# First node tiles normalised during the preparation, and a projection with x two macros ahead and edge counting one macro later

### What does this kernel compute?

```python
xn = _layernorm(x)                                   # 6250 x 512, float32
feat_v = xn @ W_val + b_val
el = einsum((xn @ W_src + b_src).reshape(N, 8, 64), attn_l)   # 8 numbers a node
er = einsum((xn @ W_dst + b_dst).reshape(N, 8, 64), attn_r)
e = leaky(el[src] + er[dst])
a = exp(e - segment_max(e, dst)[dst]); a = a / segment_sum(a, dst)[dst]
rst = segment_sum(feat_v[src] * a, dst)
x = x + rst + linear_attention(xn)
x = x + experts(_layernorm(x))
```

### What was edited?

The seven x tiles of macro 0 are loaded and normalised in `prep_weights`. The destinations are loaded there too, and `er_edge` is cleared, and `Wk` and `Wv` loaded, at the start of the projection. In the projection the tile of macro m+2 is loaded as soon as its buffer has been transposed in macro m; counting and placing of macro m run during macro m instead of m-1, searching and fetching for m+1 during m as before. `er` gets its own double buffer `ev`. The loop over the middle macros is written out, and separate semaphores replace the one counter of VectorE's steps. The core of the diff:

```diff
 prep_weights, sync
+            for j in range(TM):
+                sp.dma_start(C["xs"][:, 0, j, :], x_rows[j]).then_inc(x_loaded[j], 16)
             sp.dma_start(wsrc[:, :, :], dram["W_src"]...).then_inc(loaded, 16)
...
+            for a, name in enumerate(("dst", "dst_before")):
+                for hf in range(2):
+                    sp.dma_start(C["ints"][:, a, hf, :], dram[name]...).then_inc(ints_loaded, 16)
...
-            for w in ("wk", "wv"):
-                sp.dma_start(C[w][:, :, :], ...).then_inc(wv_loaded, 16)
 prep_weights, vector (before the wait for the weights)
+            for j in range(TM):
+                dve.wait_ge(x_loaded[j], 16)
+                nc.vector.bn_stats(st[:, j, :], C["xs"][:, 0, j, :]).then_inc(measured, 1)
...
+            for j in range(TM):
+                nc.vector.tensor_scalar(C["xs"][:, 0, j, :], C["xs"][:, 0, j, :], C["mom"][:, 0, j, 0:1], C["mom"][:, 0, j, 1:2],
+                                        ALU.subtract, ALU.mult).then_inc(normed, 1)
             dve.wait_ge(loaded, 6 * 16)
 project_nodes, sync
-            def macro(m, q, u, more=True):
-                if more:
-                    load(*next_of(m, q, u))
+            def macro(m, q, u, more=True, far=True):
                 sp.dma_start(acc_macros[m], bc(blank[:, :].unsqueeze(1), [P, TM, AW])).then_inc(blanked, 16)
                 for j in range(TM):
...
                     sp.dma_start(dram["xnT"][n], xT[:, j, :, :]).then_inc(t_stored[j], 16)
+                    if far:
+                        load(m + 2, q, j)
...
-            load(0, 0, 0)
-            sp.wait_ge(blanks, 2)
+            for j in range(TM):
+                load(1, 1, j)
+            sp.wait_ge(blanks, 3)
+            sp.dma_start(dram["er_edge"]..., bc(nil[:, :].unsqueeze(1), ...)).then_inc(cleared, 16)
+            for w in ("wk", "wv"):
+                sp.dma_start(C[w][:, :, :], ...).then_inc(w_loaded, 16)
 project_nodes, gpsimd
                 if more:
-                    look(m + 1)
-                pool.wait_ge(v, m * PLACED + PLACED)
+                    look(m + 1, 1 - q)
+                if not later(m):
+                    pool.wait_ge(cleared, 16)
+                pool.wait_ge(placed, m * PLACED + PLACED)
                 for j in range(TM):
                     pool.wait_ge(biased, m * TM + j + 1 + 2)
                     pool.indirect_dma_start(out=dram["er_edge"], ...
-                                            in_=vr[:, j, 1, VH - H:VH], ...).then_inc(e_stored[j], 16)
+                                            in_=ev[:, q, j, :], ...).then_inc(e_stored[q][j], 16)
 project_nodes, scalar (behind the copy of tile j)
-                    if more and 1 <= j <= 4:
-                        if j == 1:
-                            act.wait_ge(v, m * PLACED + PLACED)
-                        for i in range((j - 1) * TM // 4, j * TM // 4):
-                            count_edges(m + 1, i)
-                if more:
-                    root(m + 1, 1 - q)
+                    if j == shift and later(m):          # shift: 2 in macro 0, else 0
+                        act.wait_ge(placed, m * PLACED)
+                    for i in range(2 * (j - shift), min(TM, 2 * (j - shift) + 2)):
+                        if i >= 0:
+                            count_edges(m, i)
+                    if more and j == 4:
+                        root(m + 1, 1 - q)
-            for j in range(TM):
-                count_edges(0, j)
-            over_macros(act, macro, more=False)
+            whole_macros(macro)
 project_nodes, vector
+            MEASURES, SEARCHES = (0, 1, 3, 5, 7), (0, 2, 3, 5, 7)
...
-                    if more and 1 <= j < TM - 3:
-                        for i in range((j - 1) * TM // (TM - 4), j * TM // (TM - 4)):
+                    if more and j < 4:
+                        for i in range(MEASURES[j], MEASURES[j + 1]):
                             measure(*next_of(m, q, u), i)
-                    if more and j == TM - 3:
+                    if more and j == 4:
                         factors(m + 1, 1 - q)
-                    if more and j == TM - 2:
-                        place(m + 1, 1 - q)
-                        search(m + 2, 0, TM // 2)
-                    if more and j == TM - 1:
-                        search(m + 2, TM // 2, TM)
+                    if j == (5 if later(m) else 6):
+                        place(m, q)
...
+                    nc.vector.tensor_tensor(ev[:, q, j, :], pV[s][1][:, VH - H:VH], C["vbias"][:, 2 * VH - H:2 * VH], ALU.add)
                     nc.vector.tensor_tensor(vr[:, j, 0, :], pV[s][0][:, 0:VH], C["vbias"][:, 0:VH], ALU.add)
-                    nc.vector.tensor_tensor(vr[:, j, 1, :], pV[s][1][:, 0:VH], ...).then_inc(biased, 1)
+                    nc.vector.tensor_tensor(vr[:, j, 1, 0:VH - H], pV[s][1][:, 0:VH - H], ...).then_inc(biased, 1)
+                    if more and j < 4:
+                        search(m + 1, 1 - q, SEARCHES[j], SEARCHES[j + 1])
-            search(0)
-            for j in range(TM):
-                measure(0, 0, 0, j)
-            factors(0, 0)
-            norm(0, 0, 0)
-            norm(0, 0, 1)
-            place(0, 0)
-            search(1)
-            over_macros(dve, macro, more=False)
+            search(0, 0)
+            whole_macros(macro)
 prep_edges
-            sp.dma_start(ints[:, a, hf, :], ...).then_inc(loaded, 16)
-            sp.dma_start(dram["er_edge"]..., bc(nil[:, :].unsqueeze(1), ...)).then_inc(blanked, 16)
...
-            dve.wait_ge(loaded, 64)
```

More of the change, by code:

```diff
@@ L146, in prep_weights @@
         prod = fixed(ctx, nc, "pw_prod", [P, 2, D])
+        st = fixed(ctx, nc, "pw_st", [P, TM, 6])
+        x_loaded = sems(ctx, nc, "pw", " ".join(f"x{j}" for j in range(TM)))
+        ints_loaded, measured, averaged, raised, rooted, turned_over, normed = sems(
+            ctx, nc, "pw", "ints measured averaged raised rooted turnedover normed")
         loaded, wv_loaded, zeroed, const, mult, folded, paired, om_cleared, om_loaded, om_scaled = sems(
@@ L197, in _ @@
             nc.vector.memset(C["pair"][HF:P, HF:P], 1.0).then_inc(paired, 1)
+            for j in range(TM):
+                dve.wait_ge(x_loaded[j], 16)
+                nc.vector.bn_stats(st[:, j, :], C["xs"][:, 0, j, :]).then_inc(measured, 1)
+            dve.wait_ge(measured, TM)
+            for j in range(TM):
+                last = nc.vector.bn_aggr(C["mom"][:, 0, j, :], st[:, j, :])
+            last.then_inc(averaged, 1)
+            dve.wait_ge(averaged, 1)
+            nc.vector.tensor_scalar(C["mom"][:, 0, :, 1], C["mom"][:, 0, :, 1], LN_EPS, None, ALU.add).then_inc(raised, 1)
+            dve.wait_ge(rooted, 1)
+            nc.vector.reciprocal(C["mom"][:, 0, :, 1], C["mom"][:, 0, :, 1]).then_inc(turned_over, 1)
+            dve.wait_ge(turned_over, 1)
+            for j in range(TM):
+                nc.vector.tensor_scalar(C["xs"][:, 0, j, :], C["xs"][:, 0, j, :], C["mom"][:, 0, j, 0:1], C["mom"][:, 0, j, 1:2],
+                                        ALU.subtract, ALU.mult).then_inc(normed, 1)
             dve.wait_ge(loaded, 6 * 16)
@@ L221, in _ @@
             dve.wait_ge(paired, 2)
+            dve.wait_ge(normed, TM)
+        @block.scalar
+        def _(act):
+            act.wait_ge(raised, 1)
+            nc.scalar.activation(C["mom"][:, 0, :, 1], C["mom"][:, 0, :, 1], ACT.Sqrt).then_inc(rooted, 1)
 def project_nodes(nc, C, dram):
     with Stage(nc) as ctx:
-        xs = fixed(ctx, nc, "pn_x", [P, 2, TM, D])
+        xs, mom = C["xs"], C["mom"]
         st = fixed(ctx, nc, "pn_st", [P, TM, 6])
-        mom = fixed(ctx, nc, "pn_mom", [P, 2, TM, 2])
         xT = fixed(ctx, nc, "pn_xT", [P, TM, KC, P])
@@ L239, in project_nodes @@
         row = fixed(ctx, nc, "pn_row", [P, TM, GE])
-        gi = fixed(ctx, nc, "pn_gi", [P, TM], I32)
-        below = fixed(ctx, nc, "pn_below", [P, 2, TM])
-        group = fixed(ctx, nc, "pn_group", [P, TM])
+        gi = fixed(ctx, nc, "pn_gi", [P, 2, TM], I32)
+        below = fixed(ctx, nc, "pn_below", [P, 2, 2, TM])
+        group = fixed(ctx, nc, "pn_group", [P, 2, TM])
+        ev = fixed(ctx, nc, "pn_ev", [P, 2, TM, H])
+        nil = fixed(ctx, nc, "pn_nil", [P, EB])
         count = fixed(ctx, nc, "pn_count", [P, 2, TM])
@@ L253, in project_nodes @@
         v_stored = sems(ctx, nc, "pn", " ".join(f"vs{j}" for j in range(TM)))
-        e_stored = sems(ctx, nc, "pn", " ".join(f"es{j}" for j in range(TM)))
+        e_stored = [sems(ctx, nc, "pn", " ".join(f"es{q}{j}" for j in range(TM))) for q in range(2)]
         fetched = sems(ctx, nc, "pn", " ".join(f"fe{j}" for j in range(TM)))
-        (blanks, blanked, numbered, searched, measured, v, rooted, counted, normed, turned, kept, projected, biased, passed, passed_p,
-         passed_v, edged, w_high) = sems(ctx, nc, "pn", "blanks blanked numbered searched measured v rooted counted normed turned kept projected biased "
```

(137 more changed lines are left out.)

43 lines of the change are left out of this document (22 added, 21 removed).

### What did one profiled run look like?

How to read it: one execution, slowest core, us unless ns; L and a number is a source line. 1 busy time by engine, 2 the same in 40 slices (tenths; PEclk the granted TensorE clock), 3 DMA queues, 4 the chain that set the end, 5 groups by cost and what they waited for, 6 DMA issues and landing times. The chain is left out here.

```text
span 2798.0 us, 37387 instructions
## 1 busy us (share of the span) xinstructions
PE 2384.3 (85%) x11976; PEld 1861.3 (67%) x11976; DVE 1750.5 (63%) x3247; ACT 994.8 (36%) x1922; POOL 1186.6 (42%) x1145
## 2 busy tenths in 40 slices
PE   0888559999998998899989996999999838888887
PEld 0676436666666666666668885787777726666665
DVE  5565348787878778777833233678887724545453
ACT  1433111222222222121223332544444327666665
POOL 1333277777777777777400000002222224444434
PEclk9999879999999999999999998999999959999999
DMA  7677478888888888888544533234444447777776
GB/s 262 213 253 247 157 235 262 257 266 256 258 252 258 248 253 257 259 251 253 171 146 162 161 130 125 76 118 171 158 171 157 159 147 163 151 165 152 154 146 104
DMA packets 243814, 544.64 MB, mean 195 GB/s; under 512 B 47087, under 2 KB 54383, under 8 KB 243636
## 3 DMA queue, kind: packets, MB, share of 16 engines
q0 software_dynamic: 103312, 316.04, 41.3%
q1 hardware_dynamic: 140324, 226.40, 24.1%
HBM read 351.22 MB, written 191.25 MB: 194 GB/s over the span
## 5 line engine op out<-in xcount | busy, mean ns | idle before, releaser
L779 POOL DMA_INDIRECT ea_rows<-vtab,ea_ix x784 | 759.2, 968 | 267.2 <-issue 226.3
L1078 PE MATMUL ea_pn<-ea_rows,ea_hot 128*97 128x264 f32 x1568 | 497.8, 400 | 80.3 <-DVE ea_rows L853 74.6
L1079 PE MATMUL ea_px<-ea_rows,ea_hot 128*97 128x264 f32 x1568 | 489.5, 395 | 0.0
L853 DVE TENSOR_TENSOR ea_rows<-ea_rows,ea_pb 128x2048 f32<-128x2048 f32 x196 | 445.9, 2275 | 1.7
L1078 PEld LDWEIGHTS ea_pn<-ea_rows,ea_hot 128*97 128x97 f32 x1568 | 253.3, 168 | 180.7 <-DVE ea_rows L853 97.1
L2243 POOL DMA_INDIRECT out_dram<-ex_y,ex_to x128 | 210.9, 1648 | 304.0 <-DVE ex_y L2344 275.2
L1079 PEld LDWEIGHTS ea_px<-ea_rows,ea_hot 128*97 128x97 f32 x1568 | 264.1, 168 | 97.6 <-issue 8.8
L975 ACT ACTIVATE ea_sums<-ea_pn 97x264 f32<-97x264 f32 x196 | 76.1, 388 | 664.0 <-PE ea_px L1079 664.0
L1776 POOL DMA_INDIRECT xe<-qr_x,qr_at x98 | 98.7, 1007 | 445.5 <-DVE qr_at L2016 418.0
L514 PE MATMUL pn_pV<-c_wval,pn_xT 128*128 128x264 f32 x784 | 199.7, 412 | 33.5 <-ACT pn_xT L357 33.5
L2377 PE MATMUL ex_ph<-ex_xTs,ex_w1s 128*128 128x512 f32 x768 | 194.5, 403 | 15.7 <-DVE ex_y L2344 14.2
(11 more groups left out here) (347 smaller groups left out, 4011.4 us busy)
## 6 DMA issues: line engine op xcount, KB each, us to landing
acc<-ea_sums SPq DMA_DIRECT2D x196, 198.0 KB
xe<-ks_blank POOLq DMA_DIRECT2D x8, 4144.0 KB
ex_x<-xe SPq DMA_DIRECT2D x32, 1036.0 KB
acc<-pn_blank SPq DMA_DIRECT2D x7, 1848.0 KB
qr_ac<-acc SPq DMA_DIRECT2D x49, 264.0 KB
vtab<-pn_v SPq DMA_DIRECT2D x49, 260.0 KB, 3.5
pn_x<-in_x SPq DMA_DIRECT2D x49, 256.0 KB, 6.9
xnT<-pn_xT SPq DMA_DIRECT2D x49, 256.0 KB, 2.1
```

Of the source, the lines that this page charges most:

```text
L779: pool.indirect_dma_start(out=rows[:, q, t, 0:VW], out_offset=None, in_=dram["vtab"], in_offset=bass.IndirectOffsetOnAxis(ap=ix[:, q, t:t ...
L853: nc.vector.tensor_tensor(part, part, bc(weight.unsqueeze(3), [P, GT, H, HF]), ALU.mult).then_inc(scaled, 1)
L1078: nc.tensor.matmul(pn[g % 2][0:WR + 1, 0:VH], hot[:, g % 2, s, :], rows[:, q, t, 0:VH], start=(s == 0), stop=(s == GT - 1))
L1079: last = nc.tensor.matmul(px[g % 2][0:WR + 1, 0:VH], hot[:, g % 2, s, :], rows[:, q, t, VH:AW], start=(s == 0), stop=(s == GT - 1))
```

### What were the times without the change?

| | before |
|---|---|
| median of 3 runs | 2798.48 us (2791.52 to 2802.03) |
| profiled execution, its own time | 2799.75 us |
| its span in the trace | 2798.0 us |
| TensorE busy over the span | 2384.3 us (85%) |
| VectorE / ScalarE / GpSimd busy | 1750.5 / 994.8 / 1186.6 us |
| `pn_pV` matmuls (L514), 784 | 199.7 us busy |
| `pn_pT` transposes (L498), 196 | 31.0 us busy, 25.6 us idle before them behind `pn_x` |
| next stage's first transfers are issued at | 337.58 us |

### Did it help?

New time over old: 0.9779, so faster.

The changed kernel takes 2732.11 us (median, 2728.75 to 2738.65), the kernel before in the same runs 2796.72 us: a ratio of 0.9779, 95% interval 0.9759 to 0.9798, so 2.2% less.

What follows compares the result with a forecast made beforehand. The prediction took TensorE, held up by stalls, to set the projection's pace: 37 us from tiles plus 22 from the head, less 4 for moved transfers and 6 for the tail, gives 49 us less, 2749 us, range 2733 to 2768.

Steps and rivals of the forecast that it cites:

- 49 tiles need 196 us and the rest is stalls: Projection, TensorE: 4.00 us a tile unstopped, 250.2 us first to last product, some 50 us stalls and lower clock.
- The stalled tile of 6.37 us: Projection: ScalarE waits 10.43 us for edge rows; the product starts 4.71 us late, sixteen taking 6.37 us at half speed.
- later counting and the early x take the stalls out: Projection: counting a macro later and loading x two macros ahead take both transfers out of the stalling order; 37 us less.
- 4.35 us a tile, 213 us: Projection after the change: estimated time per tile and for all tiles, 37 us less than before.
- First product at 52 us, 22 us sooner: Projection's head: first product needs only a transpose and a copy after preparation ends near 49; 52 instead of 73.9 us.
- x delay the weights by 6 us: Preparation: loading x (1.8 MB) delays the weights about 6 us, yet the preparation should keep its length.
- the dropped wait for integers: Preparation: the 6.13 us wait for the integers goes, helping the preparation keep its length.
- 4 us lost to the moved 5.3 MB: Projection's first macro: edge-table clearing and two weights move in, near 330 GB/s in 213 us; say 4 us lost.
- 6 us of tail: Projection's end: last places come later, seven scatters at 1.3 us trail the last tile; about 6 us more.
- The forecast's other side: Macros: transfers, not waits, limit, so stalls stay; 14, 6 and 6 us added, 2824 us; slower was given 0.02.
- 330 GB/s: Projection: rate expected in 213 us with the moved 5.3 MB added to 66.15 MB, before at a mean of 235 GB/s.

### Why was the prediction right in its direction and main mechanism, and short in its size?

The prediction gave 2749 us, a gain of 49 us; the kernel gained 64.6 us by the medians (2796.72 less 2732.11), 0.9 us past the low end of the range, 2733 us. Part of that is the base: the forecast started from 2798.48 us, and by the ratio of 0.9779 that is 2736.6 us, inside the range. In the traces the span shrank by 65.6 us, 62.2 of them up to the end of the projection.

**The main cause.** TensorE's time in the projection was lost to an order. The edge rows that ScalarE counted during a macro (seven tiles) were fetched by GpSimd only behind the seven scatters of the macro before it, the last of which needs that macro's last product. ScalarE waited for the rows ahead of the copies that feed TensorE, and TensorE stood. The change counts the rows a macro later, so their fetch stands ahead of those scatters, and ScalarE's wait for rows falls from 58.0 to 6.4 us. With the fetch alone moved behind its macro's scatters, and all else of the change kept, the wait is 97.6 us, the products take 287.3 us from first to last instead of 210.1, and the kernel takes 2814.76 us, more than before the change. So the gain needs this lead. What the regrouped VectorE work gives beside it is open: before, VectorE's search held the bias of a macro's last product for 3.8 us, and through it the scatter and the fetch, and moving the search was not tried alone.

**That 49 tiles need 196 us and the rest is stalls: right.** A tile takes 4.00 us in the new steady part too (154.21 to 158.21 us), and of the 54 us by which the old stretch (250.2 us) stood above 196, 40 are gone: it takes 210.1 us. The stalled tile of 6.37 us that the prediction read as half speed ran at a mean granted clock of 0.59, between the two levels, 1.2 and 2.4 GHz.

**That later counting and the early x take the stalls out, without a share for either: right only together.** In the old order, written out, x two macros ahead took the kernel from 2802.49 to 2812.57 us; in the new order, taking it back to one macro ahead took the kernel from 2732.11 to 2750.54 us, with VectorE waiting 32.1 us for x; 13.0 of these 18.4 us lie between the first and the last product. The early x pays only once the rows no longer stop ScalarE.

**4.35 us a tile, 213 us: too slow, and the term that was most mis-sized.** With the transfers that the change moved into the projection taken out of it again, the products take 203.8 us from first to last, 4.16 us a tile. With them it is 210.1 us, where the prediction has 213 and 4 for the crowded first macro, 217. The steady part has almost no loss left (157.42 of 160 us busy from 100 to 260 us, at a granted clock of 1.00, that is 2.4 GHz), so an allowance of 0.35 us on each of 49 tiles was wrong. Most of what remains, 11.7 us, lies in the first eight tiles (the ninth starts 43.7 us after the first instead of 32): TensorE waits 2.60 and 3.25 us and then runs one tile in 5.32 and 6.71 us instead of 3.73, at mean granted clocks of 0.71 and 0.56.

**First product at 52 us, 22 us sooner: it came at 49.1, but the reason given was partly wrong.** It had x delay the weights by 6 us and the dropped wait for integers pay for that; the weights did come 4.9 us later, and the preparation ended 2.3 us sooner than before. What failed is that normalising early was counted as a gain at all. With the first seven tiles normalised in the projection again, the projection begins 5.2 us sooner, the first product comes at 56.8 us, 7.7 us later, the last one starts at 257.1 us instead of 259.2, and the kernel takes 2734.99 us, which is not to be told apart. That first product still comes 17.1 us sooner than before the change: the projection's first loads are issued 7.5 us sooner (41.75 us against 49.30), and counting and placing no longer stand ahead of it. TensorE's early start ran into transfers that were not done: ScalarE waited 5.89 us for the rows of the first macro and 9.03 us for a store. The store was issued behind the clearing, the weights and the blanks; with the clearing and the two weights out of the projection its wait is gone, the one for rows is not.

**4 us lost to the moved 5.3 MB: the cost is there, 6.3 us, and is paid back.** With the clearing and the two weights back in the preparation the products take 6.3 us less and the preparation 4.8 us more, 2732.59 us in all.

**6 us of tail, for scatters that trail the last product: 2.7 us.** The last scatter starts at 263.77 us, 4.6 us behind the last matmul's start; before it was 2.0 us behind. Only the difference counts, and three of the last macro's seven scatters had started before that matmul.

The misses add up: 7.1 us in the tiles with the moved transfers (40.1 gained instead of 37 less 4), 2.8 in the head and 3.3 in the tail make the 13.2 us between the forecast 49 and the 62.2 that the traces show for this stretch. The forecast's other side, in which transfers keep the stalls, did not come: the large waits left are those of the first two macros.

The Trainium skill's page "Perfetto Trace Analysis", section "Optimization Strategy", says that the same gap coming again and again on the engine that should be full can mean too little SBUF or PSUM for the next tile. Here the position of one fetch in GpSimd's order, with the same buffers, made 287.3 or 210.1 us of the products' stretch: it was an order, and the same section's other advice, to find which wait ends the gap and start that dependency sooner, is the one that this trace bears out.

### What carries over to other kernels?

A step that waits for a fetched tile holds everything behind it on its engine, so the place to look is where the fetch is issued: here it stood behind seven scatters that needed the very last product. Lengthening the lead of another input first (x) left this wait in place and made the kernel 10 us slower; once the wait was gone, the same lead was worth 18 us. A start that is brought forward is worth little while its first tiles wait for other transfers: here 7.7 us of an earlier start were worth nothing.

### What did the runs show of the hardware that was not expected?

With the first tiles normalised in the projection, the DMA engines were full from 60 to 80 us, at 403 GB/s, while TensorE was busy for 19.61 of the 20 us at the full clock; in the prediction's sum 330 GB/s had counted as a reason for loss. In the changed kernel, at 395 GB/s from 60 to 100 us, TensorE was busy for only 34.15 of 40 us. So the rate alone did not hold it: in the changed kernel ScalarE waited until 60.69 us for a row (5.89 us) and until 85.20 us for a store (9.03 us), and in the other trace for neither. The Trainium skill's page "HBM Reference", section "Specifications (TRN2)", gives about 358 GB/s as a core's share and about 425 GB/s for a core that streams alone; the 403 GB/s of this trace, of a program on one core, lie above the first and below the second.
